# Attention in a language-model layer: projections, values and splits moved to other turns of the head loop

## The chip, the cores and the metric

One core of a Trainium2 chip runs the whole kernel. The metric is the device time of one execution in microseconds, lower is better. TensorE does matrix products, VectorE, ScalarE (ACT) and GpSimd (POOL) the element-wise work, and SyncE (SP) issues the DMAs.

## The reference

The kernel computes a token mixer of four layers, an attention block and a mixture-of-experts block for 2 x 2048 tokens of width 256. The change touches the attention alone, which in the reference is:

```python
B, T, C = x.shape                      # 2, 2048, 256
latent_kv = x @ w_kv_down              # rank 128
k, v = split(latent_kv @ w_kv_up)      # 16 heads of 64
q = x @ w_q
att = einsum('bqhd,bkhd->bhqk', q, k) * 64 ** -0.5
att = softmax(where(causal, att, -inf))
y = einsum('bhqk,bkhd->bqhd', att, v) @ w_out
```

## The kernel before

`build_attention` runs 32 jobs, one for each head of each batch element. A round is four jobs (`hh` 0 to 3) for a pair of heads: batch 0 head 0, batch 0 head 1, batch 1 head 0, batch 1 head 1. Jobs 0 and 2 are called even here, 1 and 3 odd. One more job, without attention of its own, prepares the first head; rounds 0 to 6 are a loop, and the last round is written out.

A job has 40 turns (`STEPS`, `NS`), one for each block of 128 keys against a block of 512 queries (`QB`): 4, 8, 12 and 16 for the four query blocks, of which 24 lie below the diagonal and 16 on it, where the block is 512, 384, 256 or 128 queries wide. The full precision of a product is had from split operands: x = hi + lo, where hi is x rounded. In turn s TensorE makes the scores of step s + 4 (`LAG`; two matmuls, `ps_s`, two banks, so that the scores of step n need the bank of step n - 2 read), then what the table `weave` lists for the turn, then the values' product of step s (three matmuls, `ps_o`). The other engines follow:

- ACT (L1195) makes `e`, the exponential of the scores. For 16 of the steps below the diagonal (`ACT_ROUNDS`) it also makes the rounded `e_hi` (L1199). At the end of a query block (turns 3, 11, 23, 39) it copies the output (L1206).
- POOL masks (L1102) and rounds (L1106) the other 24 steps, and subtracts `e_lo = e - e_hi` (L1089) for the 16 steps that ACT rounds. VectorE (L1280) subtracts it for the other 24.

All engines run the same table, so its order is each engine's own order. The table holds the preparation of the next head:

- "proj": eight products into the single bank `ps_m`, four blocks of q (two matmuls, L1342) and four of k (one, L1345), copied by ACT to `q_raw` and `k_raw` (L1166, L1168). They serve both heads of a batch element, so they are done every second job.
- "v": the values of both heads in four quarters (L1356), copied by ACT, rounded by POOL (L1128), subtracted by VectorE (L1251) in "v_split"; also every second job.
- "split" (four, one for each 512 tokens): ACT makes `q_hl` and two copies of `k_hh` (L1180 to L1182), POOL `q_hm` (L1119), VectorE the differences `q_lo` (L1243) and `k_lo` (L1246).
- "max" (40 units, `UNITS`): TensorE multiplies q and k once more in one pass (L1373, `ps_max`, three banks), VectorE reads a maximum (L1265, or L1261 with the mask). "max_end" joins the maxima of 512 queries, and "turn" brings the four joined columns into a row by four small matmuls into `ps_m` (L1384), which ACT copies (L1186). The scores of a query block need the row.

A matmul of 32-bit operands that are not rounded (L1342, L1345, L1356) leaves two records in the trace.

## Time and profile before

| | us |
|---|---|
| median of 3 runs | 3501.36 |
| lowest and highest | 3500.52, 3505.89 |
| the profiled execution | 3499.62 |
| its span, first to last instruction | 3497.9 |
| TensorE busy in it | 3074.4 |
| VectorE busy | 2647.1 |
| POOL busy | 2058.1 |
| ACT busy | 1914.2 |

Busy time is the time in which an engine had an instruction under way. Matmuls overlap, so TensorE's busy share says less of its rate than the distance between the starts does. The mixer comes first, attention runs from about 1024 to 3018 us, and the routed experts come last.

### The profile page before, as it was taken

To read this page: it belongs to the slowest core of one execution; us is meant where nothing else is said; L and a number is where in the kernel's file an instruction comes from. 1 tells how busy PE (TensorE), PEld (TensorE's weight loads), DVE (VectorE), ACT (ScalarE), POOL (GpSimd) and SP (SyncE) were. 2 spreads that over 40 slices of the span, in tenths; PEclk is the share of its full clock that TensorE was granted. 3 is DMA by queue.
4 is the path that set the end of the run, shared out by engine and by line. 5 is a ranking of instruction groups with operands and counts; after the bars stand their busy time and mean duration, and the time that the engine had idled before them with its cause. 6 is when DMAs were issued, how large, how long until landed. Compare 5 with 4: busy or idle time off the path is not lost. (4 is left out here: it accounts for less than half of the span.)

```text
span 3497.9 us, 59508 instructions
## 1 busy us (share of the span) xinstructions
PE 3074.4 (88%) x14262; PEld 2213.8 (63%) x14262; DVE 2647.1 (76%) x5066; ACT 1914.2 (55%) x3559; POOL 2058.1 (59%) x2617
## 2 busy tenths in 40 slices
PE   6889989989679999999999999999989999688297
PEld 4666666766446666666666666666666666466176
DVE  6988888888677777787787777778778778465654
ACT  4444444444256666666667667666666666300164
POOL 3545456444437777777677777777777767500154
PEclk9999999999789999999999999999999999899599
DMA  3000000000100000000000000000000000333144
GB/s 121 25 7 25 1 19 13 7 7 0 59 8 11 11 11 10 13 9 11 11 11 14 9 9 15 9 10 13 9 12 13 9 10 9 105 127 115 57 117 95
DMA packets 70839, 100.36 MB, mean 29 GB/s; under 512 B 16224, under 2 KB 48224, under 8 KB 70240
## 3 DMA queue, kind: packets, MB, share of 16 engines
q1 hardware_dynamic: 52320, 74.24, 7.1%
q0 software_dynamic: 7680, 12.72, 1.8%
q10 hardware_dynamic: 10496, 9.51, 0.8%
q8 instruction: 132, 2.16, 0.3%
q14 instruction: 211, 1.73, 0.2%
HBM read 62.50 MB, written 33.95 MB: 28 GB/s over the span
## 5 line engine op out<-in xcount | busy, mean ns | idle before, releaser
L1195 ACT ACTIVATE at_e<-at_ps_s 128x512 f32<-128x512 f32 (+3 forms) x1280 | 672.6, 530 | 413.5 <-PE at_ps_s L1301 390.8
L1089 POOL TENSOR_TENSOR at_e_lo<-at_e,at_e_hi 128x512 fp32r<-128x512 f32 x512 | 694.7, 1364 | 254.2 <-ACT at_e_hi L1199 207.2
L1265 DVE TENSOR_REDUCE at_part_max<-at_ps_max 128x1 f32<-128x512 f32 x768 | 519.9, 684 | 143.4 <-PE at_ps_max L1373 137.8
L1373 PE MATMUL at_ps_max<-at_k_hh,at_q_hl 128*128 128x512 f32 (+3 forms) x1280 | 503.2, 409 | 75.1 <-DVE at_k_lo L1246 43.3
L1280 DVE TENSOR_TENSOR at_e_lo<-at_e,at_e_hi 128x512 fp32r<-128x512 f32 (+3 forms) x768 | 511.1, 666 | 72.7 <-POOL at_e_hi L1106 69.1
L1106 POOL TENSOR_SCALAR at_e_hi<-at_e 128x512 fp32r<-128x512 f32 (+3 forms) x768 | 477.1, 621 | 145.5 <-POOL at_e L1102 97.3
L1300 PE MATMUL at_ps_s<-at_q_hl,at_k_hh 128*128 128x512 f32 (+3 forms) x1280 | 479.0, 374 | 40.0 <-ACT at_e_hi L1199 21.7
L1312 PE MATMUL at_ps_o<-at_e_hi,at_v_lo 128*66 128x512 f32 (+3 forms) x1280 | 474.3, 371 | 0.8 <-POOL at_e_hi L1106 0.8
L1315 PE MATMUL at_ps_o<-at_e_lo,at_v_hi 128*66 128x512 f32 (+3 forms) x1280 | 464.9, 363 | 10.2 <-DVE at_e_lo L1280 8.9
L1301 PE MATMUL at_ps_s<-at_q_hm,at_k_lo 128*128 128x512 f32 (+3 forms) x1280 | 470.3, 367 | 0.0
L1313 PE MATMUL at_ps_o<-at_e_hi,at_v_hi 128*66 128x512 f32 (+3 forms) x1280 | 462.2, 361 | 0.0
L1373 PEld LDWEIGHTS at_ps_max<-at_k_hh,at_q_hl 128*128 128x128 f32 x1280 | 242.3, 191 | 178.5 <-issue 83.4
L431 DVE SCALAR_TENSOR_TENSOR tm_u<-tm_xin,tm_conv_w,tm_u 128x512 f32<-128x512 f32 x384 | 320.6, 855 | 44.4 <-ACT tm_xin L332 35.2
L1300 PEld LDWEIGHTS at_ps_s<-at_q_hl,at_k_hh 128*128 128x128 f32 x1280 | 243.2, 190 | 151.0 <-ACT at_e_hi L1199 34.6
L1261 DVE CUSTOM_DVE_ANT_0 at_ps_max<-at_ps_max,at_mask_qk 128x128 f32<-128x128 f32 (+3 forms) x512 | 252.7, 494 | 101.6 <-PE at_ps_max L1373 94.0
L1199 ACT ACTIVATE at_e_hi<-at_ps_s 128x512 fp32r<-128x512 f32 x512 | 303.6, 593 | 0.8 <-PE at_ps_o L1315 0.8
L1301 PEld LDWEIGHTS at_ps_s<-at_q_hm,at_k_lo 128*128 128x128 f32 x1280 | 243.4, 190 | 38.1
L580 PE MATMUL tm_ring_a<-tm_x_hi,tm_w_in_hi 128*128 128x512 f32 x512 | 220.7, 431 | 42.7 <-DVE tm_x_lo L493 26.5
L1315 PEld LDWEIGHTS at_ps_o<-at_e_lo,at_v_hi 128*66 128x66 f32 x1280 | 176.0, 137 | 109.0 <-DVE at_e_lo L1280 20.0
L612 PE MATMUL tm_ring_d<-tm_w_out,tm_u 128*128 128x256 f32 x1024 | 233.3, 385 | 8.2 <-POOL tm_u L310 8.1
L1102 POOL TENSOR_SCALAR_AFFINE_SELECT at_e<-at_e 128x128 f32<-128x128 f32 x512 | 185.0, 361 | 93.7 <-ACT at_e L1195 49.3
L1313 PEld LDWEIGHTS at_ps_o<-at_e_hi,at_v_hi 128*66 128x66 f32 x1280 | 176.0, 137 | 92.8 <-issue 9.5
(247 smaller groups left out, 5863.8 us busy)
## 6 DMA issues: line engine op xcount, KB each, us to landing
attention_t<-at_o_sb SPq DMA_DIRECT2D x128, 128.0 KB
ro_o_slab<-attention_t SPq DMA_DIRECT2D x8, 2048.0 KB, 11.0
ex_w_up<-in_w_up SPq DMA_DIRECT2D x8, 768.0 KB, 4.0
ex_w_dn<-in_w_dn SPq DMA_DIRECT2D x8, 768.0 KB, 5.9
tm_done<-in_w_in SPq DMA_DIRECT2D x8, 512.0 KB, 5.2
h_mixed<-tm_done SPq DMA_DIRECT2D x8, 512.0 KB, 2.8
la_rows<-h_mixed SPq DMA_DIRECT2D x8, 512.0 KB, 4.6
ro_rows<-h_mixed SPq DMA_DIRECT2D x8, 512.0 KB, 5.2
```

What stands on the lines that cost most here:

```text
L431: dve.scalar_tensor_tensor(out=acc, in0=xin[:, c, j:j + BLK], scalar=conv_w[:, l, c, j:j + 1], in1=acc, op0=ALU.mult, op1=ALU.add).then_in ...
L1089: pool.tensor_tensor(e_lo[sn % E_RING][:, off:], e[sn % E_RING][:, off:], e_hi[sn % E_RING][:, off:].bitcast(F32), ALU.subtract).then_inc( ...
L1106: pool.tensor_scalar(e_hi[sn % E_RING][:, off:], e[sn % E_RING][:, off:], 1.0, 1.0, ALU.mult, ALU.mult).then_inc(e_rounded_pool.sem, 1)
L1195: act.activation(e[sn % E_RING][:, off:], ps_s[sn % S_RING][:, off:], ACT.Exp, scale=SCALE).then_inc(e_ready.sem, 1)
L1265: dve.tensor_reduce(part_max[:, i, u:u + 1], ps_max[n % MAX_RING][:, 0:w], AX.X, ALU.max).then_inc(max_read.sem, 1)
L1280: dve.tensor_tensor(e_lo[sn % E_RING][:, off:], e[sn % E_RING][:, off:], e_hi[sn % E_RING][:, off:].bitcast(F32), ALU.subtract).then_inc(e ...
L1300: pe.matmul(out[:, off:], k_hh[h][:, keys], q_hl[h][:, queries], start=True, stop=False)
L1301: pe.matmul(out[:, off:], k_lo[h][:, keys], q_hm[h][:, queries], start=False, stop=True).then_inc(s_full.sem, 1)
L1312: pe.matmul(out[:, off:], v_lo[b][:, kc, h, :], e_hi[i][:, off:], start=(kc == 0), stop=False)
L1313: pe.matmul(out[:, off:], v_hi[b][:, kc, h, :], e_hi[i][:, off:], start=False, stop=False)
L1315: pe.matmul(out[:, off:], v_hi[b][:, kc, h, :], e_lo[i][:, off:], start=False, stop=(s in ENDS)).then_inc(pv_done.sem, 1)
L1373: pe.matmul(ps_max[n % MAX_RING][:, 0:w], q_hl[hn][:, i * P:(i + 1) * P], k_hh[hn][:, u * QB:u * QB + w], start=True, stop=True).then_inc( ...
```

## The change

The table `weave` is written anew. Turns before and after:

| work | before, even job | before, odd job | after |
|---|---|---|---|
| projections | none | 0, 1, 3, 4, 6, 7, 9, 10 | even job: 17, 19, ... 31 |
| values | 13, 15, 17, 19 | none | odd job: 17, 20, 23, 26 |
| splits, ACT | 0, 2, 4, 6 | 2, 5, 8, 11 | 0, 3, 8, 14 in both |
| splits, POOL and VectorE | as ACT | as ACT | 1, 4, 9, 15 in both |
| first maximum unit | 1 | 3 | 3 |
| "turn" 0 to 3 | 21, 22, 24, 39 | 21, 22, 25, 39 | 10, 16, 34 and turn 2 of the next job |

The projections of a batch element are thus made in the job before the one that splits them for its first head. On ACT the exponential of a turn now stands ahead of the table's work. TensorE's waits for the bank `ps_m` become one rule, the copy of whatever was last put in it. On SP the loads of the q and k weights and of the value weights change places (jobs 1 and 2).

```diff
-        def projects_values(hh, rnd, runs):
+        FIRST, LAST = 3, NS - 2
+        SPLIT_AT = [0, 3, 8, 14]
+        PROJ_AT, PROJ_START, VALUES_AT = 17, 0, 17
+        TURN_AT = [10, 16, 34]
+
+        def projects(hh, rnd, runs):
             last = isinstance(rnd, int) and rnd == PAIRS - 1 and hh == HEADS_PER_ROUND - 2
-            return (hh % 2 == 0 or not runs) and not last
+            return not runs or (hh % 2 == 0 and not last)
...
             at = {s: [] for s in range(NS)}
+            if runs:
+                at[2].append(("turn", 0, NQB - 1))
             if not more:
                 return at
+            for n in range(NP):
+                if not runs:
+                    at[PROJ_START + n].append(("proj", 1, (n, n // 2 + n % 2 * NQB)))
+                elif projects(hh, rnd, runs):
+                    at[PROJ_AT + 2 * n].append(("proj", 1, (n, n // 2 + n % 2 * NQB)))
+            late = 0 if runs else 2
+            for c in range(NQB):
+                at[max(SPLIT_AT[c], late * (c + 1))].append(("split", 1, c))
+                at[max(SPLIT_AT[c], late * (c + 1)) + 1].append(("split_lo", 1, c))
             if hh % 2 == 1:
-                for n in range(NP):
-                    at[n + n // 2].append(("proj", n, n // 2 + n % 2 * NQB))
-            first, after = 3 if hh % 2 == 1 else 1, NP + NP // 2
-            for c in range(NQB):
-                at[first - 1 + (3 if hh % 2 == 1 else 2) * c].append(("split", c, c))
-            if projects_values(hh, rnd, runs):
                 for c in range(NQB):
-                    at[after + 1 + 2 * c].append(("v", c, c))
-                    at[after + 2 + 2 * c].append(("v_split", c, c))
-
-            last = NS - 2
+                    at[VALUES_AT + 3 * c].append(("v", 1, c))
+                    at[VALUES_AT + 3 * c + 1].append(("v_split", 1, c))
             for n, (i, u) in enumerate(UNITS):
-                s = max(first + n * (last - first) // NU, first + 3 * (i // KPQ))
-                at[s].append(("max", n, (i, u)))
+                s = max(FIRST + late + n * (LAST - FIRST - late) // NU, SPLIT_AT[i // KPQ] + 2)
+                at[s].append(("max", 1, (n, i, u)))
                 if i % KPQ == KPQ - 1 and u == i // KPQ:
-                    at[s].append(("max_end", u, u))
-                    at[max(s + 2, after + 2 * NQB + 1 + u)].append(("turn", u, u))
+                    at[s].append(("max_end", 1, u))
+                    if u < NQB - 1:
+                        assert s + 2 <= TURN_AT[u]
+                        at[TURN_AT[u]].append(("turn", 1, u))
             return at
```

The first place is ACT's order at the start of an even job, turns 0 and 1. `q_hl` and `k_hh` are the split's copies, `e` and `e_hi` the exponential and its rounding. Before:

```order
L1180 ACTIVATE at_q_hl1<-at_q_raw 64x512
L1181 ACTIVATE at_k_hh1<-at_k_raw 64x512
L1182 ACTIVATE at_k_hh1<-at_k_raw 64x512
...
L1195 ACTIVATE at_e4<-at_ps_s0 128x512
...
L1199 ACTIVATE at_e_hi4<-at_ps_s0 128x512
...
L1195 ACTIVATE at_e0<-at_ps_s1 128x512
```

After:

```order
L1175 ACTIVATE at_e4<-at_ps_s0 128x512
...
L1179 ACTIVATE at_e_hi4<-at_ps_s0 128x512
...
L1204 ACTIVATE at_q_hl1<-at_q_raw 64x512
L1205 ACTIVATE at_k_hh1<-at_k_raw 64x512
L1206 ACTIVATE at_k_hh1<-at_k_raw 64x512
...
L1175 ACTIVATE at_e0<-at_ps_s1 128x512
```

The split's three copies moved from ahead of the exponential and rounding of step 4 to behind them.

The second place is VectorE in the same job, between the e_lo of step 10 or 8 and the next maxima. `q_hl` and `k_lo` are the split's differences. Before, the fourth split (rows of turns 5 to 7):

```order
L1280 TENSOR_TENSOR at_e_lo3<-at_e3,at_e_hi3 128x512
L1242 REGISTER_ALU
L1243 TENSOR_TENSOR at_q_hl1<-at_q_raw,at_q_hl1 64x512
L1246 TENSOR_TENSOR at_k_lo1<-at_k_raw,at_k_hh1 64x512
L1257 REGISTER_ALU
L1265 TENSOR_REDUCE at_part_max<-at_ps_max0 128x1
```

After, the third split (rows of turns 8 and 9):

```order
L1293 TENSOR_TENSOR at_e_lo1<-at_e1,at_e_hi1 128x128
L1255 REGISTER_ALU
L1256 TENSOR_TENSOR at_q_hl1<-at_q_raw,at_q_hl1 64x512
L1259 TENSOR_TENSOR at_k_lo1<-at_k_raw,at_k_hh1 64x512
L1270 REGISTER_ALU
L1274 ISA at_ps_max1,at_part_max<-at_ps_max1,at_mask_qk 128x256
L1274 ISA at_part_max 128x1
L1270 REGISTER_ALU
L1278 TENSOR_REDUCE at_part_max<-at_ps_max2 128x1
```

The third split now comes behind all four e_lo of the second query block, and the fourth behind step 16.

The third place is TensorE. `ps_m` takes a projection, `ps_o` the values' product. Before, turn 0 of an odd job:

```order
L1300 MATMUL at_ps_s0<-at_q_hl1,at_k_hh1 128x512
L1301 MATMUL at_ps_s0<-at_q_hm1,at_k_lo1 128x512
L1337 REGISTER_ALU
L1339 REGISTER_ALU
L1342 MATMUL at_ps_m<-x_t,at_w_q 128x512 x2
L1310 REGISTER_ALU
L1311 ISA
L1312 MATMUL at_ps_o0<-at_e_hi0,at_v_lo0 66x512
```

After, turn 17 of an even job:

```order
L1313 MATMUL at_ps_s1<-at_q_hl0,at_k_hh0 128x384
L1314 MATMUL at_ps_s1<-at_q_hm0,at_k_lo0 128x384
L1351 ISA
L1356 MATMUL at_ps_m<-x_t,at_w_q 128x512 x2
L1385 REGISTER_ALU
L1387 MATMUL at_ps_max1<-at_k_hh1,at_q_hl1 128x512
L1385 REGISTER_ALU
L1387 MATMUL at_ps_max2<-at_k_hh1,at_q_hl1 128x256
```

The first projection moved from the first turn of the odd job, where no maxima are due, to turn 17 of the even job, between the scores and two maxima.

## Rows read from the trace of the kernel before

**Rows 1.** Windows: stretch, length, busy us of each engine, granted clock, DMA.

```profile
980.00:1025.00 45.00, 36.43 (x107) 18.75 (x108) 38.35 (x91) 19.48 (x37) 6.80 (x11) 0.77 0.01 3
...
1525.00:1775.00 250.00, 231.81 (x1127) 162.80 (x1125) 190.43 (x373) 168.96 (x327) 181.70 (x247) 0.99 0.05 11
```

**Rows 2.** Timeline of TensorE: start us, duration us, line, tiles, shape, count.

```profile
1516.12 0.39 PE L1373 MATMUL at_ps_max<-at_k_hh,at_q_hl 128*128 128x512 f32 x1
...
1519.61 0.40 PE L1315 MATMUL at_ps_o<-at_e_lo,at_v_hi 128*66 128x512 f32 x1
...
1472.14 1.02 PE L1345 MATMUL at_ps_m<-c_t,at_w_k 128*128 128x512 f32 x2
...
1554.51 1.06 PE L1356 MATMUL at_ps_m<-at_w_v,c_t 128*128 128x128 f32 x8
```

**Rows 3.** Windows: an even and an odd job, each cut after 16 turns.

```profile
1532.26:1561.15 28.89, 22.48 (x113) 16.19 (x114) 24.98 (x45) 21.16 (x42) 22.63 (x27) 1.00 0.07 17
1561.15:1594.87 33.72, 32.55 (x176) 24.16 (x175) 26.14 (x52) 19.31 (x38) 25.01 (x38) 1.00 0.02 6
1594.87:1627.29 32.42, 30.31 (x122) 18.57 (x121) 21.62 (x43) 25.41 (x49) 19.74 (x27) 1.00 0.07 15
1627.29:1658.08 30.79, 30.75 (x162) 22.88 (x161) 23.81 (x51) 18.21 (x36) 24.03 (x34) 1.00 0.02 6
```

**Rows 4.** Waits of TensorE, whole span: line, releaser, us in sum, times, longest.

```profile
PE at_ps_max L1373 <- DVE at_k_lo L1246: 43.3, 41, 2.3
...
PE at_ps_s L1300 <- ACT at_e_hi L1199: 21.7, 30, 1.2
PE at_ps_max L1373 <- DVE at_part_max L1265: 21.6, 30, 1.7
...
PE at_ps_m L1384 <- DVE at_minus_max L1273: 14.1, 18, 1.2
```

**Rows 5.** One tile's instructions (ns min/median/max), then two timelines, VectorE and POOL.

```profile
L1089 POOL TENSOR_TENSOR at_e_lo<-at_e,at_e_hi x512: 1263/1297/1746, 1033.0 to 3011.3; 128x512 fp32r<-128x512 f32 x171
...
L1280 DVE TENSOR_TENSOR at_e_lo<-at_e,at_e_hi x768: 271/681/1783, 1028.4 to 3017.8; 128x512 fp32r<-128x512 f32 x160, 128x128 fp32r<-128x128 f32 x32
...
L1106 POOL TENSOR_SCALAR at_e_hi<-at_e x768: 299/620/1096, 1027.1 to 3017.4; 128x512 fp32r<-128x512 f32 x160, 128x128 fp32r<-128x128 f32 x32
L1102 POOL TENSOR_SCALAR_AFFINE_SELECT at_e<-at_e x512: 285/294/761, 1026.6 to 3016.9; 128x128 f32<-128x128 f32 x171
...
L1119 POOL TENSOR_SCALAR at_q_hm<-at_q_hl x128: 612/689/1046, 989.0 to 2935.5; 64x512 fp32r<-64x512 f32 x128
L1243 DVE TENSOR_TENSOR at_q_hl<-at_q_raw,at_q_hl x128: 684/986/1749, 989.3 to 2932.9; 64x512 fp32r<-64x512 f32 x128
...
1537.34 1.75 DVE L1243 TENSOR_TENSOR at_q_hl<-at_q_raw,at_q_hl 64x512 fp32r<-64x512 f32 x1 [0.55 <-ACT at_q_hl L1180]
...
1537.25 2.98 POOL L1089 TENSOR_TENSOR at_e_lo<-at_e,at_e_hi 128x512 fp32r<-128x512 f32 x2 [0.50 <-POOL at_q_hm L1119]
```

**Rows 6.** Timeline of ACT at the start of an even job.

```profile
1911.18 0.58 ACT L1206 ACTIVATE at_o_sb<-at_ps_o 66x512 f32<-66x512 f32 x1
1911.79 0.63 ACT L1180 ACTIVATE at_q_hl<-at_q_raw 64x512 fp32r<-64x512 f32 x1
...
1913.50 0.57 ACT L1195 ACTIVATE at_e<-at_ps_s 128x512 f32<-128x512 f32 x1
1913.97 0.58 ACT L1199 ACTIVATE at_e_hi<-at_ps_s 128x512 fp32r<-128x512 f32 x1
```

**Rows 7.** The page's groups: line, count | busy us, mean ns | idle before, releaser.

```profile
L1265 DVE TENSOR_REDUCE at_part_max<-at_ps_max 128x1 f32<-128x512 f32 x768 | 519.9, 684 | 143.4 <-PE at_ps_max L1373 137.8
...
L1261 DVE CUSTOM_DVE_ANT_0 at_ps_max<-at_ps_max,at_mask_qk 128x128 f32<-128x128 f32 (+3 forms) x512 | 252.7, 494 | 101.6 <-PE at_ps_max L1373 94.0
```

**Rows 8.** A wait in TensorE's timeline, and the window behind it.

```profile
1914.39 0.50 PE L1373 MATMUL at_ps_max<-at_k_hh,at_q_hl 128*128 128x128 f32 x2 [2.17 <-DVE at_k_lo L1246]
...
1914.30:1918.60 4.30, 4.21 (x18) 3.47 (x18) 3.34 (x8) 3.91 (x8) 3.04 (x3) 0.62 0.14 44
```

More of the change, by code:

```diff
@@ L1107, in job @@
                                            ALU.mult).then_inc(e_rounded_pool.sem, 1)
-                    for what, n, c in todo[s]:
-                        if what == "split":
+                    for what, _, c in todo[s]:
+                        if what == "split_lo":
                             cs = slice(c * QB, (c + 1) * QB)
@@ L1163, in job @@
                                 if c == 0:
[L1165 removed]
+                                    act.wait_ge(los.sem, los.done(g + 1 if runs else g))
                                 act.activation(q_raw[:, cs], ps_m[:], ACT.Copy).then_inc(proj_drained.sem, 1)
@@ L1184, in job @@
                             cs = slice(c * QB, (c + 1) * QB)
[L1185 to L1186 removed]
+                            of = hn if to else 1 - hn
+                            row = (1 - of) * HD
+                            act.wait_ge(turned.sem, turned.done(g + to, c + 1))
+                            act.activation(q_hm[of][row:row + 1, cs], ps_m[row:row + 1, :],
                                            ACT.Copy).then_inc(turned_drained.sem, 1)
[L1188 to L1200 removed]
                     if runs and s in ENDS:
@@ L1237, in job @@
                 for s in range(NS):
-                    for what, n, c in todo[s]:
-                        if what == "split":
+                    for what, _, c in todo[s]:
+                        if what == "split_lo":
                             cs = slice(c * QB, (c + 1) * QB)
```

69 lines of the change are left out of this document (33 added, 36 removed).

## The prediction

> **What bounds the kernel now.** I read the page's share of the span first, then the stage, then one pair of jobs, then who waited for whom. Attention runs from 1024 to 3018 us, and in it TensorE is busy 232 of every 250 us at a granted clock of 0.99 [rows 1]. That looks full, but a matmul's row is longer than its place in the stream: fifteen 512-column matmuls in a row start 3.49 us apart in sum, so one costs 0.233 us, 0.4545 ns a column [rows 2]. That gives a floor. A job has 17,408 columns of keys and queries, run twice for scores, three times for values and once for the maxima: 104,448 columns, 47.5 us. The turned maxima, 2,048 columns, add 0.9. A pair of jobs adds the projections, four of q with four matmul records and four of k with two, at 0.43 us each (1.02 less 0.59) [rows 2]: 10.3 us; and the values, 32 records at 0.11 us: 3.5 us. The floor of a pair is 2 x 48.4 + 10.3 + 3.5 = 110.6 us. The measured pair is 28.89 + 33.72 + 32.42 + 30.79 = 125.8 us [rows 3]: TensorE stands idle, or in half-visible gaps, for 15.2 us.
>
> Where? The rows split each job after 16 of its 40 turns. In those 16 turns 40,576 columns are due (two maxima more in an even job). Even job (values there): floor 18.9 + 1.8 = 20.7, measured 28.9, lost 8.2. Its rest: floor 31.3, measured 33.7, lost 2.4. Odd job (all projections there): floor 18.4 + 10.3 = 28.7, measured 32.4, lost 3.7. Its rest: 30.0 against 30.8, lost 0.8. So nearly everything is lost in the stretch where the new head's q and k are split, and the odd job loses less because 10.3 us of projections keep TensorE working while the others catch up.
>
> What TensorE waits for there is VectorE: for k_lo 43.3 us, for a maximum read 21.6, and for ACT's rounded exponential 21.7 [rows 4]. Behind VectorE stands what it shares with POOL. k_lo and q_lo take 0.68 us alone and up to 1.75; the 1.75 us one began 0.09 us after a POOL subtraction of 1.29 us, and ended 0.55 us after that one, the first of the row's two [rows 5]. They take turns.
>
> **The port, counted.** Per job, in the first 16 turns, POOL has 8 subtractions (1.29), 8 roundings (five of 0.62, then 0.51, 0.41, 0.30 as the block narrows; the two inner ones lie between the row's median and its minimum), 4 masks (0.29), 4 q_hm (0.62): 18.3 us [rows 5]. VectorE has 8 pieces q_lo/k_lo (0.69) and 8 e_lo (four of 0.69, then 0.54, 0.41 and two of 0.28): 9.8 us, or 7.8 when only the 0.55 us that a blocked one adds is counted. Together 26.1 us against 18.9 us of TensorE. This is as much before as after: the change moves it, and removes none.
>
> The Trainium skill (SBUF — State Buffer, Who interferes with whom) says that a VectorE instruction with two SBUF inputs and a GpSimd instruction that reads SBUF exclude each other, for the whole instruction. By that rule the sum would be 18.3 + 9.8 = 28.1 us, the first halves 0.5 to 1 us longer than I forecast below, and the time about 3498 us. The trace shows the exclusion, but with an overlap of about 0.14 us.
>
> **The change, part by part.** (1) Projections leave the odd job's turns 0 to 10 for the even job's 17 to 31, values leave the even job's 13 to 19 for the odd job's 17 to 26. TensorE's work is the same. Both first halves now have the bare floor of 18.9 us (the turn of the last maximum, now in turn 2, and the first one, now in turn 10, are in it). The odd job's cover of 10.3 us is gone. (2) Splits stand at turns 0, 3, 8, 14 instead of 0, 2, 4, 6 (even) and 2, 5, 8, 11 (odd), with POOL's and VectorE's part one turn later. (3) ACT does the exponential ahead of the split. (4) The last turned maximum no longer stands in turn 39, where TensorE waited 14.1 us in the stage for minus_max [rows 4]. It costs ACT 0.5 us in the crowded turn 2. (5) On SP the two loads of weights swap places; what they wait for (projections of the job before, values of the job before) is over then, so no store is held up: nothing.
>
> Now the first 16 turns of the new job, by going down the queues from the start of turn 0. ACT's pace: 0.48 us for an exponential, 1.7 for the three copies of a split, 0.6 for the output [rows 6]. The output copy of the job before ends at 0.7, exponential and rounding of step 4 at 1.8, split 0 at 3.5, step 5 at 4.5. Scores in turn 3 reuse step 5's bank; TensorE is there at 3.2: 1.3 us lost, in place of the wait for k_lo, which is ready by 4.9. ACT goes on with step 6, the turned maximum, step 7 (6.5), split 1 (8.2), the output copy (8.7), step 8 (9.2). TensorE reaches turn 6 at 8.0, gets step 8's bank at 9.25, and the next maximum needs k_lo of split 1, which VectorE has at 9.6: 1.5 us lost. POOL masks and rounds steps 8 to 11 and q_hm between 9.6 and 15.5, VectorE's e_lo of each follows, so it comes to split 2 at about 16, 2 us behind ACT, takes turns with POOL there until 19.0 and has read maximum 7 by 19.5 (0.68 and 0.49 us a read [rows 7]). With three maximum banks TensorE needs that at 16.7, in turn 11: 2.8 us lost. Small ones follow, and turn 15 ends near 25.4: 6.5 us lost.
>
> From the port's side: 26.1 us, of which 3.0 (subtraction 18, rounding 19, the last pair) may be undone when TensorE leaves turn 15, and 0.9 us at the start in which there is little for it to do: 24.0 us if it never pauses. I take 25.0, nearer the queue count, so 6.1 us lost in each first half. In the rests the projections and values stand where the port has room (POOL busy 25.0 of 33.7 us and 24.0 of 30.8 [rows 3]); I take 0.7 and 0.8, the odd job's own measured 0.8 (the even job's 2.4 went with its values in turns 13 to 19 and its last turn). The odd first half thus pays 2.4 more, the even one 2.1 less, the even rest 1.7 less.
>
> Pair: 110.6 + 12.2 + 1.5 = 124.3 us, 1.5 less than 125.8. Fifteen such pairs: -23 us; the last pair, which prepares one head only: -2. The preparing job before the loop (1025 less 980 us, VectorE 38 of 45 us busy [rows 1]) has the same maxima to read: 0, within 2 either way. From the profiled execution's 3499.6 us: 3475; its median is 1.8 us higher: **3476 us**.
>
> **Bounds.** Below: the port without any pause, first halves 23.5 us: 121.4 a pair, -67, and 3430. Above: the first half of the even job as measured, less its values, 28.9 - 1.8 = 27.1 us: 128.6 a pair, +42, and 3543. Clock: after 2.17 us of idleness TensorE's next 4.3 us ran at a granted 0.62, part at 1.2 instead of 2.4 GHz [rows 8]; the new wait of 2.8 us in turn 11 is of that size, and would cost up to 1.4 us where nothing else is late. It is in the upper bound.
>
> **The rivals.** (a) Slower. The mechanism is the lost cover: in turns 0 to 15 of the odd job TensorE has nothing to do while the port works off 26 us. It decides from a first half of 25.7 us on. For it: the even job's first half was 27.1 us without values, with the same port work. Against it: there all four splits stood within 7 turns, ahead of the exponentials, and ACT's queue of turns 0 to 7 (splits 6.8 us, exponentials 4.7, output 0.6) was 12.1 us against TensorE's 8.8. Price: 3508 to 3543 us. (b) No change: the first halves come out between 25.5 and 25.9 us, the odd job gives back what the even one gains; 3494 to 3508 us. The Trainium skill's rule, as weighed above, points here. (c) The port becomes continuous, since work is spread out: 3430, and a little less if more of it is left for the second half. (d) ACT's order was what mattered: only 21.7 us of TensorE's waits name its rounding [rows 4]; if those go and nothing comes in their place, about 3480, not to be told from my forecast by time alone, only by the waits.
>
> **How the numbers follow.** A forecast around 3476 (3450 to 3494), with (d) in it: 0.37. (c), below 3450: 0.18. (b): 0.14. (a): 0.31. A run cannot tell less than 0.2%, 7 us, from nothing: faster 0.55, same 0.14, slower 0.31. The range of 3425 to 3545 leaves out about 0.1 above and 0.08 below.
>
> **What would show it.** Windows of a pair: both first halves near 25 us, no longer 28.9 and 32.4; the even rest longer than 40, the odd rest near 34. Waits: k_lo's 43 us smaller, those for a read maximum larger, those for minus_max gone. Wrong if the first halves differ by more than 1 us between odd and even, if either is under 23.5 or over 27.1, or if rests lose more than 2 us, which would put the loss with ps_m's single bank.

## The result and the profile after

| | before | after |
|---|---|---|
| median, us | 3503.39 | 3548.49 |
| lowest and highest, us | 3500.52, 3505.89 | 3541.34, 3550.49 |
| the profiled execution, us | 3499.62 | 3547.8 |

There are four runs of each kernel. The changed kernel is slower: ratio 1.0125, 95% interval 1.0108 to 1.0143. The forecast was 3476 us.

Windows of the kernel after, one even job and the odd one behind it (jobs 8 and 9, as in [rows 3]) and the next even job, each cut after 16 turns. Columns as in [rows 1].

```profile
1551.10:1578.59 27.49, 22.42 (x103) 15.60 (x104) 19.50 (x40) 19.82 (x39) 19.19 (x27) 0.94 0.07 18
1578.59:1619.37 40.78, 40.36 (x178) 26.71 (x177) 26.21 (x54) 23.18 (x45) 24.44 (x35) 1.00 0.02 5
1619.37:1644.16 24.79, 22.10 (x106) 15.76 (x105) 22.66 (x41) 20.50 (x40) 19.40 (x27) 0.93 0.10 25
1644.16:1680.78 36.62, 34.55 (x187) 25.57 (x185) 30.24 (x57) 21.06 (x41) 28.65 (x39) 1.00 0.02 5
1680.78:1705.90 25.12, 22.05 (x107) 15.78 (x104) 22.49 (x41) 20.37 (x40) 19.78 (x27) 0.93 0.08 19
```

The 24.79 and 25.12 us are the forecast 25.0, and 40.78 is near the forecast 40.5 (48.4 - 18.9 + 10.3 + 0.7). Two numbers are not as forecast: the rest of the odd job, 36.6 instead of 33.8 us (48.4 - 18.9 + 3.5 + 0.8), and the first 16 turns of a round's first job, 27.5 instead of 25.0. The table has the same four pieces for every kernel of this study: from the start of a job's first score matmul to that of its turn 16, and from there to the next job, as means of jobs 4 to 27 of the profiled execution. The first three rows are needed here; the others belong to the experiments.

| kernel | even, 16 turns | even, rest | odd, 16 turns | odd, rest | pair | median, us |
|---|---|---|---|---|---|---|
| before | 28.7 | 33.7 | 32.4 | 31.1 | 125.9 | 3503 |
| forecast | 25.0 | 40.5 | 25.0 | 33.8 | 124.3 | 3476 |
| after | 26.5 | 40.8 | 24.8 | 36.8 | 128.9 | 3548 |
| proj_back | 26.5 | 36.0 | 33.2 | 30.0 | 125.8 | 3498 |
| table_first | 27.9 | 40.3 | 26.7 | 37.1 | 132.0 | 3602 |
| no_back_edge | 25.4 | 40.7 | 24.6 | 35.7 | 126.4 | 3508 |
| ps_m_later | 26.4 | 41.2 | 24.8 | 35.7 | 128.0 | 3533 |
| v_lo_later | 26.5 | 40.8 | 24.6 | 34.4 | 126.3 | 3514 |
| splits_dense | 26.6 | 40.1 | 25.2 | 34.5 | 126.4 | 3511 |
| turn_39 | 26.6 | 41.3 | 26.5 | 36.9 | 131.4 | 3574 |
| all_three | 26.1 | 40.6 | 24.7 | 34.4 | 125.7 | 3499 |
| before_exp_first | 28.7 | 34.1 | 32.1 | 31.5 | 126.3 | 3506 |
| before_no_edge | 28.3 | 33.7 | 32.2 | 30.8 | 124.9 | 3488 |
| combined | 26.3 | 33.8 | 31.7 | 30.7 | 122.5 | 3454 |
| combined_dense | 26.5 | 33.9 | 32.0 | 30.9 | 123.3 | 3460 |
| split_11 | 27.4 | 40.1 | 25.5 | 34.7 | 127.7 | 3537 |
| dense_v_lo_later | 26.6 | 40.1 | 25.2 | 33.7 | 125.6 | 3503 |
| q_hm_on_act | 25.5 | 41.6 | 24.5 | 35.7 | 127.2 | 3527 |
| combined_dense_no_edge | 25.3 | 33.4 | 31.7 | 30.7 | 121.1 | 3435 |
| moved_no_edge | 25.3 | 40.1 | 24.8 | 33.5 | 123.8 | 3472 |
| before_exp_late_lo | 29.4 | 34.1 | 33.0 | 31.5 | 127.9 | 3534 |

From forecast to after it is 4.6 us a pair, and 16 x 4.6 = 74 us of the 72 that the forecast missed by. So the miss has two places: the odd rest with 3.0 us, and the even first half with 1.5 (the mean of 2.8 in a round's first job, 27.8, and 0.2 in its third, 25.2). The even rest adds 0.3, the odd first half takes off 0.2.

What TensorE waited for in attention, kernel after (as [rows 4]):

```profile
PE at_ps_s L1313 <- ACT at_e_hi L1179: 40.2, 31, 1.4
PE at_ps_max L1387 <- DVE at_part_max L1274: 34.5, 33, 1.7
PE at_ps_max L1387 <- DVE at_k_lo L1259: 33.5, 42, 2.7
PE at_ps_o L1328 <- DVE at_e_lo L1293: 16.0, 33, 0.7
PE at_ps_m L1369 <- ACT at_q_hm L1212: 9.1, 16, 0.6
```

The wait for minus_max is gone, k_lo's is smaller (43.3 before) and the one for a read maximum larger (21.6 before), as announced. e_hi's has grown from 21.7 to 40 us (1.3 us in each of 31 jobs, the stop in turn 3 of the queue walk). The last two lie in the odd job's rest: e_lo's was 8.9 us before, ps_m's is new.

A low clock stands in the first 16 turns too. Turns 4 and 5 of job 9 have no wait, and take 2.50 and 1.72 us where the same columns at the full clock need 1.3 us each:

```profile
1625.73:1628.23 2.50, 2.50 (x9) 1.72 (x8) 2.24 (x5) 2.45 (x5) 2.22 (x3) 0.51 0.00 0
1628.23:1629.95 1.72, 1.72 (x7) 1.33 (x6) 1.66 (x4) 1.20 (x3) 0.57 (x2) 0.72 0.10 25
```

The granted clock fell to 0.51 there, behind the stop in turn 3. It costs nothing in this place. In job 13 the clock stays at 1.00, TensorE begins turn 6 at 9.6 us into the job instead of 10.6, and waits for the k_lo of the second split, which VectorE has at 10.6 us in both; both begin turn 7 at 11.9 us.

**The round's first job.** POOL's timeline there, after, with the gap before each row in brackets:

```profile
1552.93 0.30 POOL L1116 TENSOR_SCALAR at_e_hi<-at_e 128x128 fp32r<-128x128 f32 x1 [0.19 <-POOL at_e L1112]
1555.50 1.28 POOL L1099 TENSOR_TENSOR at_e_lo<-at_e,at_e_hi 128x512 fp32r<-128x512 f32 x1 [2.27 <-ACT at_e L1175]
1557.14 0.62 POOL L1129 TENSOR_SCALAR at_q_hm<-at_q_hl 64x512 fp32r<-64x512 f32 x1 [0.36 <-POOL at_e_lo L1099]
```

And before, at the same place:

```profile
1533.29 0.30 POOL L1106 TENSOR_SCALAR at_e_hi<-at_e 128x128 fp32r<-128x128 f32 x1 [0.20 <-POOL at_e L1102]
1536.13 0.62 POOL L1119 TENSOR_SCALAR at_q_hm<-at_q_hl 64x512 fp32r<-64x512 f32 x1 [2.54 <-issue]
```

POOL does nothing for 2.3 to 2.5 us where its program returns to the loop's first instruction. What it had to do next was ready in both kernels. ACT's instructions that q_hm (before) and the subtraction (after) need:

```profile
1532.93 0.63 ACT L1180 ACTIVATE at_q_hl<-at_q_raw 64x512 fp32r<-64x512 f32 x1
1552.44 0.59 ACT L1179 ACTIVATE at_e_hi<-at_ps_s 128x512 fp32r<-128x512 f32 x1
```

Before, most of the pause was hidden one instruction later: the subtraction behind q_hm had to wait for ACT's rounding of step 4, which stood behind the split's copies. It starts 5.0 us into job 8 and 4.35 us into job 10, which has no back edge ahead of it. After, ACT rounds first and nothing hides the pause: 4.4 us into job 8, 2.5 into job 10. VectorE's k_lo of the second split ends 12.6 us into job 8 and 10.7 into job 10, and TensorE pays for that in turn 6:

```profile
1563.87 0.49 PE L1387 MATMUL at_ps_max<-at_k_hh,at_q_hl 128*128 128x512 f32 x1 [2.50 <-DVE at_k_lo L1259]
```

The clock adds to it. Windows of turns 6, 7 and 8 of job 12, also the first of its round:

```profile
1818.23:1823.16 4.93, 2.38 (x7) 1.48 (x8) 4.67 (x9) 0.71 (x2) 3.87 (x7) 0.71 0.12 27
1823.16:1824.97 1.81, 1.81 (x7) 1.33 (x6) 1.81 (x6) 0.28 (x1) 1.35 (x3) 0.50 0.01 5
1824.97:1827.37 2.40, 2.40 (x7) 1.58 (x6) 1.09 (x3) 1.20 (x3) 0.36 (x1) 0.54 0.04 10
```

Job 10 takes 0.98 and 1.38 us for turns 7 and 8. Jobs 4, 12 and 20, where the clock stays low for nearly all of turn 8, take 28.1 us for the 16 turns; jobs 8, 16 and 24, where the clock comes back within it, take 27.5 to 27.7. How much of the 2.8 us is the clock and how much the wait alone, these rows do not say.

**The odd job's rest.** VectorE in turns 18 to 22 of job 13, after:

```profile
1907.95 0.76 DVE L1293 TENSOR_TENSOR at_e_lo<-at_e,at_e_hi 128x512 fp32r<-128x512 f32 x1 [0.53 <-POOL at_e_hi L1116]
1910.54 0.76 DVE L1264 TENSOR_TENSOR at_v_lo<-at_v_raw,at_v_hi 128x512 fp32r<-128x512 f32 x1 [1.83 <-POOL at_v_hi L1138]
1911.22 0.68 DVE L1278 TENSOR_REDUCE at_part_max<-at_ps_max 128x1 f32<-128x512 f32 x1
1911.82 1.30 DVE L1293 TENSOR_TENSOR at_e_lo<-at_e,at_e_hi 128x384 fp32r<-128x384 f32 x1
1913.05 0.68 DVE L1278 TENSOR_REDUCE at_part_max<-at_ps_max 128x1 f32<-128x512 f32 x1
1913.65 1.48 DVE L1293 TENSOR_TENSOR at_e_lo<-at_e,at_e_hi 128x256 fp32r<-128x256 f32 x1
```

v_lo stands at the head of VectorE's queue and waits 1.83 us for POOL's rounding. Behind it the maxima and e_lo are late, and now fall beside POOL's work: the e_lo of 384 columns takes 1.30 us, that of 256 1.48 us, where a 512-column one takes 0.68 alone [rows 5]. POOL beside these two:

```profile
1911.43 1.28 POOL L1099 TENSOR_TENSOR at_e_lo<-at_e,at_e_hi 128x512 fp32r<-128x512 f32 x1
1913.57 1.28 POOL L1099 TENSOR_TENSOR at_e_lo<-at_e,at_e_hi 128x512 fp32r<-128x512 f32 x1
```

A smaller part is in turn 17, where the first value product waits for the bank ps_m, since ACT copies turned maximum 1 only behind two exponentials:

```profile
1904.93 1.13 PE L1369 MATMUL at_ps_m<-at_w_v,c_t 128*128 128x128 f32 x8 [0.57 <-ACT at_q_hm L1212]
```

### The profile page after: what moved, and what is told of

It reads as the page before. It is cut to its first block and busy times, and to the rows that moved or that the text cites. A ratio compares the mean times of both kernels' runs of the same rounds, so it can differ in the third digit from the quotient of the medians.

```text
span 3546.1 us, 59483 instructions
## 1 busy us (share of the span) xinstructions
PE 3100.2 (87%) x14262; PEld 2229.1 (63%) x14262; DVE 2710.5 (76%) x5066; ACT 1913.1 (54%) x3559; POOL 2056.4 (58%) x2617
## 3 DMA queue, kind: packets, MB, share of 16 engines
q14 instruction: 211, 1.73, 0.2%
## 5 line engine op out<-in xcount | busy, mean ns | idle before, releaser
L1293 DVE TENSOR_TENSOR at_e_lo<-at_e,at_e_hi 128x512 fp32r<-128x512 f32 (+3 forms) x768 | 614.7, 801 | 98.7 <-POOL at_e_hi L1116 97.8
L1387 PE MATMUL at_ps_max<-at_k_hh,at_q_hl 128*128 128x512 f32 (+3 forms) x1280 | 520.7, 428 | 76.3 <-DVE at_part_max L1274 34.5
L1116 POOL TENSOR_SCALAR at_e_hi<-at_e 128x512 fp32r<-128x512 f32 (+3 forms) x768 | 462.2, 602 | 175.9 <-POOL at_e L1112 97.3
L1325 PE MATMUL at_ps_o<-at_e_hi,at_v_lo 128*66 128x512 f32 (+3 forms) x1280 | 466.8, 365 | 0.0
L580 PE MATMUL tm_ring_a<-tm_x_hi,tm_w_in_hi 128*128 128x512 f32 x512 | 222.5, 435 | 44.0 <-DVE tm_x_lo L493 26.7
L285 POOL TENSOR_TENSOR tm_rstd<-tm_var_eps,tm_minus_half 128x4 f32<-128x4 f32 x32 | 33.6, 1051 | 340.6 <-DVE tm_var_eps L470 340.6
## 6 DMA issues: line engine op xcount, KB each, us to landing
attention_t<-at_o_sb SPq DMA_DIRECT2D x128, 128.0 KB
```

Source lines behind the costliest of these rows:

```text
L1116: pool.tensor_scalar(e_hi[sn % E_RING][:, off:], e[sn % E_RING][:, off:], 1.0, 1.0, ALU.mult, ALU.mult).then_inc(e_rounded_pool.sem, 1)
L1293: dve.tensor_tensor(e_lo[sn % E_RING][:, off:], e[sn % E_RING][:, off:], e_hi[sn % E_RING][:, off:].bitcast(F32), ALU.subtract).then_inc(e ...
L1325: pe.matmul(out[:, off:], v_lo[b][:, kc, h, :], e_hi[i][:, off:], start=(kc == 0), stop=False)
L1387: pe.matmul(ps_max[n % MAX_RING][:, 0:w], q_hl[hn][:, i * P:(i + 1) * P], k_hh[hn][:, u * QB:u * QB + w], start=True, stop=True).then_inc( ...
```

## The experiments

Each is the changed kernel (or, where it says so, the one before) with the edit shown. `SPLITS` and the like stand for the four or eight turns of the table; where nothing is said they are those of the changed kernel.

**What costs the time: four undoings.**

```diff
# proj_back: projections to the odd job, values to the even job
-PROJ: even job 17, 19, ... 31;       VALUES: odd job 17, 20, 23, 26
+PROJ: odd job 0, 1, 3, 4, ... 10;    VALUES: even job 17, 20, 23, 26
-SPLITS odd = [0, 3, 8, 14]
+SPLITS odd = [2, 5, 8, 11]
```

> The changed kernel with the two tables exchanged back: projections in the odd job's turns 0 to 10, values in the even job's 17, 20, 23, 26, the odd job's splits at 2, 5, 8, 11 as before. Even job's spread splits, ACT's order and the last turned maximum stay as changed. Theory 1 (the prediction's mechanism was right up to turn 16, and the changed kernel loses in the rest of the job that has the values, 2.9 us a pair, and after the loop's back edge, 1.35 us a pair): the even job's rest now has that loss and takes 36.8 us, its first 16 turns 25.1 and 27.8 us, the odd job goes back to 32.4 and 30.8: 126.5 us a pair, 2.4 less than 128.9, so about 3512 us. Rival, lost cover (the projections under the odd job's splits were worth more than the halves show): 125 us or less a pair and 3485 us or less. Rival, ACT's order or the late turned maximum costs the time: no better than 3540.

Measured 3498.15 us, ratio to before 0.9989 (0.9975 to 1.0003), 50 us below the changed kernel where 36 were expected. The even first half is theory 1's; the odd one is 0.8 us longer than expected, both rests 0.8 shorter (36.0, and 30.0 without the wait in turn 39). Lost cover is not excluded by it, since this kernel carries the value loss too.

```diff
# table_first, ACT
-                    on, sn = ahead(s, LAG)   # exponential and e_hi, then the table's work
+                    for what, to, c in todo[s]:   # the table's work, then exponential and e_hi
```

> The changed kernel with ACT's work of the table ahead of the exponential again, all else as changed. Theory 1: the copy of turned maximum 1 (turn 16) is no longer queued behind an exponential, so the first projection and the first values in turn 17 do not wait for ps_m (0.57 us there now, 9.1 us in the stage gone); the split's copies stand ahead of e_hi in turns 0, 3, 8, 14, so its waits grow from 40 to 50 us or more. Together within 10 us of 3548. Rival (ACT's order is the cause of the slowdown): 3515 or less, and e_hi's waits back to near 22 us.

3602.25 us, ratio 1.028 (1.0256 to 1.0303). Both expectations fail in the time; theory 1's signs came, the wait for ps_m gone and e_hi's larger, but at 88 us and not 50. ACT's order is worth 54 us in the changed kernel: first halves 27.9 and 26.7 us instead of 26.5 and 24.8, and in the list of TensorE's waits:

```profile
PE at_ps_s L1318 <- ACT at_e_hi L1217: 88.3, 88, 1.4
PE at_ps_max L1392 <- DVE at_k_lo L1264: 54.1, 33, 2.7
```

It is thus no part of the slowdown but the part of the change that holds it down.

```diff
# no_back_edge
-            with nc.Fori(0, PAIRS - 1, engines=(eng.engine,), hint_back_edge=True) as rnd:
+            for rnd in range(PAIRS - 1):
```

> The changed kernel with the seven rounds of attention written out one after another instead of a loop; the same instructions in the same order. Theory 1: POOL stands still for 2.3 to 2.5 us after the loop's back edge, and with the splits spread out TensorE waits for that in turn 6 of the round's first job (27.8 us for its first 16 turns, against 25.1 in the round's third job and 25.0 in the last round, that has no back edge). All jobs come to 25.1: 6 or 7 times 2.7 us less, 3530 us. Rival (the round's first job is slow for what it loads or for batch 0): it stays at 27.8, and the time within 5 us of 3548. Rival 2 (straight code has a price of its own, loading of instructions): above 3550.

3508.24 us, ratio 1.0022 (1.0007 to 1.0037), 40 us less, twice what was expected. The round's first job goes from 27.8 to 25.5 us in its first 16 turns (means), and POOL's gap at its start is gone:

```profile
1805.38 0.30 POOL L1121 TENSOR_SCALAR at_e_hi<-at_e 128x128 fp32r<-128x128 f32 x1 [0.20 <-ACT at_e_hi L1184]
1805.64 1.29 POOL L1104 TENSOR_TENSOR at_e_lo<-at_e,at_e_hi 128x512 fp32r<-128x512 f32 x1
```

That is 6 x 2.3 = 14 us. The other part lies in the odd jobs, 0.2 us in the first half and 1.1 in the rest, and theory 1 did not have it. The program has 49,742 instructions in its trace instead of 59,483, the loop's register and branch instructions being gone; whether that is the cause is not shown. The profiled execution took 3520 us, 12 above the median: its preparing job ran at a granted clock of 0.65 and took 57.1 us, with the same instructions that take 48.4 us at 0.86 in the changed kernel. So less than 10 us between two single executions says little; the table's four pieces leave the preparing job out.

```diff
# ps_m_later
-PROJ: 17, 19, ... 31;   VALUES: 17, 20, 23, 26
+PROJ: 18, 20, ... 32;   VALUES: 18, 21, 24, 27
```

> The changed kernel with the projections one turn later (18, 20, ... 32) and the values at 18, 21, 24, 27. Theory 1: what turn 17 loses in both rests (0.87 and 0.68 us, the wait for ACT's copy of turned maximum 1 out of the single bank ps_m) is gone: up to 1.5 us a pair, 3525 to 3540, and the wait for at_q_hm in ps_m (9.1 us, 16 times) not in the list. Rival (the bank is not to blame, the rest loses what the other engines are late by in any case): the wait moves to another name and the time is within 4 us of 3548.

3533.28 us, ratio 1.0097 (1.0073 to 1.0121): 15 us, within theory 1. The wait for ps_m in turn 17 is gone from the list, the odd rest 1.1 us shorter, the even rest 0.4 us longer. The waits for a read maximum grew from 34.5 to 49.8 us, so part of it moved on, as the rival says.

**How many losses there are.**

```diff
# v_lo_later: VectorE's part of a value quarter
-at[VALUES_AT + 3 * c + 1].append(("v_split", 1, c))     # POOL and VectorE
+at[VALUES_AT + 3 * c + 1].append(("v_split", 1, c))     # POOL
+at[VALUES_AT + 3 * c + 3].append(("v_lo", 1, c))        # VectorE
```

> The changed kernel with VectorE's part of a value quarter (v_lo) three turns behind the quarter's products (turns 20, 23, 26, 29) instead of one; POOL's rounding stays where it was. Theory 1: in the odd job's rest VectorE's queue stands behind v_lo, which waits for POOL's rounding (gap of 1.83 us), and TensorE waits for e_lo in turns 21, 22 and 26; three turns later the rounding is long done. Odd rest 36.8 to about 35: 1 to 2.4 us a pair, 3512 to 3532, and the waits for VectorE's e_lo (16.0 us) halved. Rival (the port's work is what fills these turns, wherever v_lo stands): the e_lo waits move to later turns and the time stays within 5 us of 3548. Rival 2 (only ps_m, turn 17, is to blame; ps_m_later took 1.1 us out of the odd rest): 3548 too.

3514.33 us, ratio 1.0034 (1.0020 to 1.0048): 34 us. The odd rest is 34.4, and nothing else moved. VectorE's groups for v_lo (busy us, mean ns, then idle time before it), after and with this edit:

```profile
L1264 DVE TENSOR_TENSOR at_v_lo<-at_v_raw,at_v_hi 128x512 fp32r<-128x512 f32 x64 | 62.7, 980 | 43.4 <-POOL at_v_hi L1138 43.4
```

```profile
L1269 DVE TENSOR_TENSOR at_v_lo<-at_v_raw,at_v_hi 128x512 fp32r<-128x512 f32 x64 | 65.8, 1028 | 0.0
```

The 43.4 us of standing in front of v_lo are gone when it comes two turns later.

```diff
# splits_dense
-SPLITS = [0, 3, 8, 14]
+SPLITS = [0, 2, 4, 6]
```

> The changed kernel with the four splits at turns 0, 2, 4, 6 in both jobs, as the even job had them before, and all else as changed. Theory 1: spreading was right for the port, since ACT's queue of turns 0 to 7 (12.1 us against 8.8 of TensorE) decides there: first 16 turns 26 to 27 us in both jobs instead of 24.8 and 26.5 (a mean of the round's two even jobs), 1.5 to 2.5 us a pair more, 3570 to 3590. Rival (the port is the bound, and it holds the same work in the first 16 turns either way): 3548 within 7. Rival 2 (spreading is what leaves POOL's pause after the back edge uncovered): the round's first job comes down from 28.1 to 26 and the time to 3530.

3511.49 us, ratio 1.0024 (1.0014 to 1.0034): 37 us faster, where theory 1 had it 22 to 42 slower. The first halves hardly move (26.6 and 25.2 against 26.5 and 24.8), as the first rival says of the port, though its time is missed too. But the odd rest drops from 36.8 to 34.5. Spreading the splits gave nothing in the 16 turns and left VectorE with work that met the values after them.

```diff
# turn_39: the last turned maximum
-at[2].append(("turn", 0, NQB - 1))     # next job
+at[NS - 1].append(("turn", 1, NQB - 1))
```

> The changed kernel with the last turned maximum in turn 39 again instead of turn 2 of the next job. Theory 1: TensorE waits there again for the joined maximum (14.1 us in 18 jobs before), and what ACT saves in turn 2 (0.5 us) comes back only where the job waits for ACT: between -8 and +15 us, 3553. Rival (ACT's crowded turn 2 costs more than the wait in turn 39; turn 3 loses 2.1 to 2.3 us now): 3530 or less.

3574.2 us, ratio 1.0188 (1.0154 to 1.0221): 26 us slower, with runs from 3554.6 to 3588.4. The profiled execution is the slowest of them, so its pieces say more than the median does. Only some 8 us (0.5 in each even rest) is the wait in turn 39. Most of the rest is in the first odd job of each round, 28.4 us for the 16 turns and 24.6 in the second one. Windows of turns 9 and 10, 11, 12, 13, and 14 and 15 of such a job:

```profile
1381.62:1384.62 3.00, 2.98 (x18) 2.15 (x17) 2.67 (x6) 2.95 (x6) 2.61 (x6) 1.00 0.01 3
1384.62:1388.37 3.75, 1.55 (x8) 0.92 (x7) 3.69 (x9) 2.39 (x5) 3.04 (x5) 0.81 0.01 2
1388.37:1391.04 2.67, 2.67 (x8) 1.80 (x8) 2.10 (x7) 1.19 (x2) 2.30 (x2) 0.50 0.22 51
1391.04:1393.60 2.56, 2.56 (x7) 1.68 (x6) 1.12 (x3) 1.08 (x2) 0.23 (x2) 0.50 0.02 5
1393.60:1396.29 2.69, 2.69 (x14) 1.95 (x12) 1.19 (x3) 1.87 (x4) 2.01 (x2) 0.97 0.00 0
```

In turn 11 TensorE is busy 1.55 of 3.75 us, and turns 12 and 13 then run at a granted clock of 0.50, the 1.2 GHz level, at 2.67 and 2.56 us where 1.4 is usual.

```diff
# all_three: no_back_edge + ps_m_later + v_lo_later
```

> The changed kernel with the three named losses taken out together: rounds written out (no back edge), projections and values one turn later (ps_m), v_lo three turns behind its products. Theory 1 (these three are what the prediction missed, and they add up): 40 us from the first, 15 from the second, 1 us a pair or more from the third: 3470 to 3485, near the forecast of 3476. Rival (they share one slack: without the back edge the odd rest was already 1.1 us shorter, as with ps_m_later): 3495 to 3508.

3498.97 us, ratio 0.9992 (0.9982 to 1.0001). The three single edits gave 40, 15 and 34 us, together 50: the rival. All three had shortened the same odd rest, which stands at 34.4 with v_lo_later alone and with all three. Some 10 of the missing 39 us are something else: the even first halves take 26.1 us, and 25.4 in no_back_edge, because the granted clock falls in more of them behind turn 11 (last section).

**Is the one slack real, and what limits the first halves?**

```diff
# split_11: SPLITS = [0, 3, 8, 14] -> [0, 3, 8, 11]
# dense_v_lo_later: splits_dense + v_lo_later
# q_hm_on_act, ACT, behind the split's three copies; POOL's q_hm removed
+act.activation(q_hm[hn][hi, cs], q_raw[hi, cs], ACT.Copy).then_inc(q_hi2.sem, 1)
```

> The changed kernel with the fourth split at turn 11 (POOL's and VectorE's part 12) instead of 14 (15), the others at 0, 3, 8 as changed. Theory 1 (what the fourth split leaves VectorE to do in turns 15 to 17 is what meets the values from turn 17 on; three turns earlier it is worked off by then): odd rest 34.4 to 35 instead of 36.8, first halves up to 0.5 us longer: 3510 to 3525. Rival (it is the number of splits within the first 7 turns that counts, as in splits_dense): 3540 or more.

> The changed kernel with splits at 0, 2, 4, 6 in both jobs and v_lo three turns behind its products: the two edits that took 37 and 34 us out of 3548 each by itself, both by a shorter odd rest (34.5 and 34.4 instead of 36.8). Theory 1 (one slack, the two cures don't add up; 34.4 is near the floor of 33.1 and only the second values' turn can give more): 3500 to 3511. Rival (two losses): 3475 to 3485.

> The changed kernel with q_hm, the second rounded copy of q, made by ACT straight behind the split's three copies instead of by POOL: 4 x 0.62 us a job less on POOL and on the port, 4 x 0.4 us more on ACT, same values. Theory of the prediction (the port is what the first 16 turns wait for, 26.1 us of it): 23.6 us of port, first halves 0.5 to 1.5 us shorter, 3500 to 3530. Rival (ACT's queue sets them; e_hi is TensorE's largest wait with 40 us): first halves 1 to 1.7 us longer, 3580 to 3600.

split_11: 3537.45 us, ratio 1.0101 (1.0084 to 1.0119). The odd rest is 34.7, as theory 1 says, so it is the fourth split that loads it. But the first halves are 0.9 and 0.7 us longer, and the time misses its expectation by 12 us. dense_v_lo_later: 3502.85, ratio 0.9996 (0.9986 to 1.0005). Two cures of 37 and 34 us make 46: one slack, with a last 0.8 us (odd rest 33.7). q_hm_on_act: 3526.6 us, ratio 1.0059 (1.0042 to 1.0076), in the port theory's range, but not where that put it. With 2.5 us less for the port, the first halves without a pause of POOL or a fallen clock went only from 24.8 to 24.5 us (odd) and from 25.2 to 25.0 (even). The 22 us come from the odd rest (1.1) and from the round's first job, less the even rest's 0.8. So at 25 us the port is not what sets the first half alone; TensorE's waits there are now ACT's (e 68, e_hi 61 us in the stage). As ACT has four copies a job more here, the run does not say how far the port alone had set the 24.8 us.

**The kernel before, with single edits.**

```diff
# before_exp_first: ACT's exponential ahead of the table's work
# before_exp_late_lo: the same, and
+at[first + (3 if hh % 2 == 1 else 2) * c].append(("split_lo", c, c))   # POOL, VectorE: one turn behind ACT
# before_no_edge: the rounds written out, as in no_back_edge
```

> The kernel before with one edit: ACT makes the exponential and its rounding ahead of the table's work in every turn. Theory 1 (the order is worth what TensorE waits for e_hi, 21.7 us, and splits that come later cost some of it back as waits for k_lo, since here ACT's three copies head the chain to VectorE): 3480 to 3500. Rival (the order is worth as much here as in the changed kernel, where undoing it cost 54 us): 3450 to 3465. Rival 2 (with dense splits it only delays them): 3505 or more.

> The kernel before with its seven rounds of attention written out instead of a loop. Theory 1 (POOL's pause after the back edge is hidden there behind ACT's split, which stands ahead of the exponential): the round's first job and its third are alike already (28.7 and 28.3 us), so 0 to 3 us less: 3500. Rival (code without a loop saves in every job, as the odd rest's 1.1 us in no_back_edge hints): 3465 to 3485.

> The kernel before with ACT's exponential first (before_exp_first, 3506 us, where TensorE's waits for k_lo grew from 43 to 75 us) and also POOL's and VectorE's part of each split one turn later. Theory 1 (the two edits belong together: with exponential first ACT's copies come late in the turn, and VectorE stands at the head of its queue waiting for them; one turn later it does its e_lo and maxima meanwhile): k_lo's waits 45 us or less, 3485 to 3497. Rival (the maxima of a new 512 tokens need k_lo in that same turn, so that it only moves): 3503 or more.

before_exp_first: 3506.38 us, ratio 1.0018 (1.0008 to 1.0027), against all but the second rival: the wait for e_hi went, and the one for k_lo rose from 43.3 [rows 4]:

```profile
PE at_ps_max L1373 <- DVE at_k_lo L1246: 75.3, 43, 4.1
```

before_exp_late_lo: 3534.35 us, ratio 1.0103 (1.0086 to 1.0120), k_lo's waits at 88 us: my reason for the difference between the two kernels falls. Why ACT's order is worth 54 us in one and nothing in the other stays open.

before_no_edge: 3487.62 us, ratio 0.9957 (0.9942 to 0.9971), 14 us less, between theory 1 and the rival. The round's first job gained 0.5 us in its first 16 turns (28.8, then 28.3), so POOL's pause was mostly hidden there. The rest is 0.3 us in other halves and 0.8 at the edge itself (rest of a round's last job 31.6, then 30.8).

**Versions that beat both.**

```diff
# combined: proj_back + no_back_edge
+VALUES: even job 18, 21, 24, 27, v_lo three turns behind;   TURNS odd = [21, 22, 34]
# combined_dense: with the loop;       combined_dense_no_edge: rounds written out. Both:
-SPLITS even = [0, 3, 8, 14]
+SPLITS even = [0, 2, 4, 6]
# moved_no_edge: splits_dense + v_lo_later + no_back_edge
```

> Projections in the odd job's turns 0 to 10 as before, values in the even job at 18, 21, 24, 27 with v_lo three turns behind, splits spread in the even job (0, 3, 8, 14) and as before in the odd one (2, 5, 8, 11), exponential first, last turned maximum in turn 2, the odd job's turned maxima at 21, 22, 34, and rounds written out. Theory 1 (the pieces measured apart add up: even job 25.1 + 34.4, odd job 33.2 + 30.1 = 122.8 us a pair, 6 less than 128.9 in the changed kernel): 3450 to 3465. Rival (the projections as cover under the odd splits give no more than proj_back had, the rest is shared slack): 3480 to 3500.

> As combined, but with the loop, and the even job's splits at 0, 2, 4, 6 as before. Theory 1: first 16 turns of the even job 26.6 us in the mean (as in splits_dense), its rest 34.4 or, with the fourth split done early, 34.0, the odd job 33.2 + 30.1: 124.1 us a pair, 3470. Rival (POOL's pause after the back edge costs 2.6 us in each round's first job whichever way the splits stand, and more behind values that end late): 3485 or more.

> As combined (rounds written out), with the even job's splits at 0, 2, 4, 6 instead of 0, 3, 8, 14. Theory 1 (the even job's first 16 turns are 25.7 us whenever nothing from the back edge comes in, against 25.0 to 26.5 in combined, where the wait of turn 11 lets the clock fall in some rounds, and its rest 33.4 against 33.8): 3445 to 3455, the same as combined. Rival (spreading is worth what the prediction gave it, 2.1 us in the even first half): 3475 or more.

> combined_dense_no_edge (3435 us) with projections and values in the changed kernel's jobs: projections in the even job's 17 to 31, values in the odd job's 17, 20, 23, 26, splits at 0, 2, 4, 6 in both jobs, v_lo three turns behind, rounds written out. Theory 1 (lost cover: the same VectorE and POOL work needs 25 us under a first half with or without 10.3 us of projections, and with them it is hidden): even job 25.3 + 40.1, odd job 25.2 + 33.6 = 124.2 us a pair against 121.1 there: 3 us more, 3480 to 3490. Rival (cover is worth nothing, what combined_dense_no_edge gained is order and v_lo): 3435 to 3450.

combined: 3453.99 us, ratio 0.9869 (0.9853 to 0.9886), as the sum of pieces said. combined_dense, with the loop: 3460.45, ratio 0.9883 (0.9867 to 0.9900), 10 us better than expected. combined_dense_no_edge: 3435.21, ratio 0.9800 (0.9777 to 0.9823), better than expected too and the best of all: the even job's spread splits cost 19 us against [0, 2, 4, 6], 1.0 of the 1.4 us a pair in the first half. It is the clock that makes them dear: ten of combined's twelve even jobs 4 to 26 take 26.5 us or more for the 16 turns, and the two in which the clock did not fall behind turn 11 take 24.9, less than the 25.3 of the dense ones. moved_no_edge: 3472.26, ratio 0.9925 (0.9905 to 0.9945), 8 us under theory 1's range. Windows of jobs 6 and 7, moved_no_edge:

```profile
1401.38:1426.62 25.24, 21.06 (x107) 14.24 (x104) 22.50 (x42) 21.57 (x42) 21.84 (x27) 1.00 0.08 19
1426.62:1466.77 40.15, 40.15 (x179) 26.87 (x177) 25.00 (x52) 21.96 (x44) 23.48 (x35) 1.00 0.02 4
1466.77:1491.57 24.80, 20.92 (x106) 14.32 (x104) 22.14 (x42) 21.66 (x42) 21.40 (x27) 1.00 0.07 17
1491.57:1525.09 33.52, 33.52 (x186) 25.85 (x185) 29.19 (x56) 19.74 (x40) 28.66 (x39) 1.00 0.02 5
```

And combined_dense_no_edge:

```profile
1399.56:1424.83 25.27, 21.12 (x106) 14.28 (x104) 22.54 (x42) 21.59 (x42) 21.87 (x27) 1.00 0.10 24
1424.83:1458.28 33.45, 33.45 (x187) 25.89 (x185) 29.42 (x56) 19.50 (x40) 28.46 (x39) 1.00 0.02 5
1458.28:1489.95 31.67, 30.17 (x126) 18.59 (x124) 22.71 (x44) 25.68 (x49) 18.41 (x27) 1.00 0.06 13
1489.95:1520.62 30.67, 30.41 (x158) 22.50 (x157) 24.03 (x51) 18.26 (x37) 24.70 (x35) 1.00 0.02 5
```

The rests are full in both (TensorE busy 40.15 of 40.15, 33.52 of 33.52). With projections in it the odd first half takes 31.67 us instead of 24.80, 6.9 more for 10.3 us of work. The projections' 10.3 us and the values' 3.5 change places between the rests (40.15 and 33.52 against 33.45 and 30.67), and the pair is 123.7 against 121.1: 2.7 us a pair, 37 us in the median. The two kernels also differ in the odd job's splits ([0, 2, 4, 6] against [2, 5, 8, 11]), in its turned maxima and in the turn at which the values begin, so what the cover alone is worth is not isolated.

## Why the prediction was wrong

- **The floor and what is lost before**: right. The best kernel's pair of 121.1 us still stands above the floor of 110.6, nine tenths of it in the first halves (25.3 + 31.7 against 18.9 + 28.7).
- **First 16 turns, 25.0 us in each job**: right in the sum in three of four jobs (24.8, 25.2, 24.8), and its three stops are there by the queue walk, not all in size: 1.3 us of waiting in turn 3 as forecast; k_lo of the second split, which holds turn 6, at 10.6 us instead of 9.6, but with TensorE there at 9.6 (job 13) instead of 8.0, so some 0.9 lost (1.5 forecast); some 1.5 in turn 11 (2.8). The sum is nearer than its terms, which is luck in part. The credit was misplaced: spreading the splits is worth 0.4 to 0.5 us of a first half (splits_dense 25.2 and 25.7 in jobs without a back edge ahead), ACT's order 1.9 and 2.7 (table_first 26.7 and 27.9). The Trainium skill's rule (SBUF — State Buffer, Who interferes with whom), exclusion for the whole instruction, would by the forecast's estimate have made these halves 0.5 to 1 us longer; the measured ones are not, and q_hm_on_act shows the port as only one of two limits there.
- **The same 25.0 us for a round's first job**: wrong, 27.8. The step that failed is the walk "from the start of turn 0", which began with POOL free. POOL's pause of 2.54 us stood in the trace before, ahead of a wait for ACT's rounding that hid most of it and that the change took away. With the fall of the clock behind it, it cost 1.3 us a pair, and no_back_edge removed it.
- **The even rest, 0.7 us lost**: right, 40.8 against 40.5. The preparing job, too: from its first projection to turn 0 of the first job it is 48.4 us before and after. No run takes the two loads on SP apart.
- **The odd rest, "0.8 ... where the port has room"**: wrong, and the largest step, 3.0 us a pair. The 0.8 was that of a rest without values. Two costs were known from the queues and were not walked through there: the fourth split, which the change puts at turn 14 and 15, and v_lo one turn behind its products. Either one taken away gives 2.3 us back, both together 3.1. The upper bound of 3543 let only the first halves grow and kept this term at 0.8, so the measured time could stand above it.
- **What would prove it wrong**: the sign named was a rest that loses over 2 us, and that came; the culprit named with it, ps_m's single bank, is 1.1 us of the 3.0 at most (ps_m_later). Two more signs came with the round's first job: over 27.1 us, and over 1 us apart from the odd ones.
- **Rival (a), slower by lost cover**: the sign was right and the time just above its range of 3508 to 3543, but its own mark, a first half of 25.7 us or more, was passed only behind the back edge. The forecast had 2.4 us a pair of lost cover in the sum; the two best placements differ by 2.7, other edits included. **(b) and (c)** did not come. **(d)**, ACT's order: priced by the 21.7 us of waits that name e_hi, it is worth 54 us in the changed kernel and nothing in the one before, so the waits of that list were a bound for neither.
- **Sums**: the lower bound by its own terms is 3434 (3501 - 67), not 3430, and VectorE's share of the port, 9.8 us less 0.14 for each of 16 instructions, is 7.6 us, not 7.8. Neither changes the outcome.

With the two faults taken out and the projections and values left where the change put them (moved_no_edge) the pair is 123.8 us and the time 3472, the forecast's 124.3 and 3476. That is a kernel with other splits too, so it supports the sum's terms, not the spreading.
